# A fourth result buffer in the edge build, with the kept diagonal blocks in WA and the value weights loaded after them

### What does this kernel compute?

```python
def _L0_gnn_ref(x, edge_index, eps, W1, b1, W2, b2, gamma, beta):
    i, j = (edge_index[0], edge_index[1])
    agg = jax.ops.segment_sum(x[j], i, num_segments=x.shape[0])
    h = (1.0 + eps) * x + agg
    h = jax.nn.relu(h @ W1.T + b1)
    h = h @ W2.T + b2
    ...
edge_index = jnp.stack([src, dst])
h = jnp.maximum(_layernorm(x, axis=-1), 0.0)
x = x + _L0_gnn_ref(h, edge_index, ...)
h = jnp.maximum(_layernorm(x, axis=-1), 0.0)
x = x + _L1_gnn_ref(h, src, dst, ...)          # attention over the edges
x = x + _L2_gnn_ref(...)                        # edges weighted by a gate
x = x + _L3_gnn_ref(...)                        # mean over the edges
```

### What was edited?

There are four result buffers of a whole group (columns 0 to 5007 of `X`), so ACT waits for group g-4 instead of g-3, and a semaphore `win_moved3` joins the three (two other semaphores are merged into `rows_io` to make room for it). The kept blocks lie in `WA`, so the value weights are loaded only when the blocks are back (`eps` = 20), and all rows of `x` are loaded right after the build.

```diff
-WB_N = 3
+WB_N = 4
-        self_cols = X[:, :, :].rearrange("p t o -> p (t o)")[:, 3840:3840 + N]
+        self_cols = WA[:, 0:N]
         winbuf = [X[:, :, :]...[:, q * GH * QUART:(q + 1) * GH * QUART] for q in range(WB_N)]
...
-            load_x(0, 7, "x_in")
+            load_x(0, T - 1, "x_in")
+            load_last_x()
             sp.wait_ge(sem("hw"), T)
             sp.wait_ge(sem("l0_w_in"), 32)
+            sp.wait_ge(sem("eps"), 2 * T)
             for p in range(PAIRS):
                 sp.dma_start(wa4[:, :, p * P:(p + 1) * P],
...
-            sp.wait_ge(sem("eps"), 2 * T)
-            load_x(7, T - 1, "x_in")
-            load_last_x()
...
             pool.wait_ge(sem("bc_in"), 48)
-            pool.wait_ge(sem("x_in"), 9 * 16 + 48)
+            pool.wait_ge(sem("x_in"), 9 * 16 + 32)
```

More of the change, by code:

```diff
@@ L307, in load_last_x @@
                 sp.dma_start(X[0:rows(T - 1), T - 1, :], A["x"][(T - 1) * P:N, :]).then_inc(sem("x_in"), 16)
-            sp.dma_start(growI, A["dst_rows"]).then_inc(sem("rows_in"), 16)
-            sp.dma_start(K1[:, :], A["k1"][:, 0:NK1]).then_inc(sem("rows_in"), 16)
+            sp.dma_start(growI, A["dst_rows"]).then_inc(sem("rows_io"), 16)
+            sp.dma_start(K1[:, :], A["k1"][:, 0:NK1]).then_inc(sem("rows_io"), 16)
             load_x(0, 2, "x_in0")
@@ L441, in _ @@
                 sp.wait_ge(sem("out_ready"), t + 1)
-                sp.dma_start(out[t * P:t * P + rows(t), :], X[0:rows(t), t, :]).then_inc(sem("out_done"), 16)
-            sp.wait_ge(sem("out_done"), 16 * T)
+                sp.dma_start(out[t * P:t * P + rows(t), :], X[0:rows(t), t, :]).then_inc(sem("rows_io"), 16)
+            sp.wait_ge(sem("rows_io"), 2 * 16 + 16 * T)
         @block.tensor
@@ L957, in _ @@
             ve.memset(x_sq[:, :], 0.0).then_inc(sem("x_stats_free"), 1)
-            dve.wait_ge(sem("rows_in"), 2 * 16)
+            dve.wait_ge(sem("rows_io"), 2 * 16)
             link(ve.tensor_copy(growF, growI))
```

### What did one profiled run look like?

One profiled execution on the slowest core, in us unless ns is written; L12 is line 12 of the kernel. 1 busy time (PEld: TensorE's weight loads), 2 busy tenths in 40 slices (PEclk: granted clock), 3 DMA queues, 4 the chain that ended last, 5 costly groups with the idle time before them and its releaser, 6 DMA issues.

```text
span 1175.9 us, 16886 instructions
## 1 busy us (share of the span) xinstructions
PE 1067.0 (91%) x5904; PEld 693.7 (59%) x5904; DVE 615.6 (52%) x1823; ACT 441.6 (38%) x757; POOL 145.1 (12%) x172
## 2 busy tenths in 40 slices
PE   4988977789998999899999999999988998899998
PEld 2455655545543455577777777774545896555443
DVE  6889998820486100466666656655368235500132
ACT  4601455420344300565556556552335413510000
POOL 0000000000024100233333100004237012000000
PEclk9999888789999999999999999999998998999999
DMA  5002599981010010545454200035001051000001
GB/s 163 1 0 75 168 238 248 244 261 25 0 61 0 1 36 1 156 133 153 135 152 133 90 1 1 2 111 205 1 1 45 1 181 39 37 1 1 9 36 43
DMA packets 73041, 93.63 MB, mean 80 GB/s; under 512 B 7113, under 2 KB 63120, under 8 KB 72966
## 3 DMA queue, kind: packets, MB, share of 16 engines
q1 hardware_dynamic: 72966, 92.62, 26.9%
HBM read 58.00 MB, written 34.60 MB: 79 GB/s over the span
## 4 chain that ended last, share of the span: by engine, by line
PE 75%; DVE 11%; issue 5%; DMA 4%; ACT 3%; SPq 1%; DVEq 0%; ACTq 0%
PE PS L753 7%; PE PS L585 7%; PE PS L736 7%; PE PS L552 7%; PE PS L903 7%; PE PS L708 7%; PE PS L938 6%; PE PS L679 5%; PE PS L608 5%; PE PS L524 3%; DMA edge_parts<-X 3%; DVE R L1209 2%; PE PS L665 2%; PE PS L865 2%; PE PS L885 2%
## 5 line engine op out<-in xcount | busy, mean ns | idle before, releaser
L552 PE MATMUL PS<-HT,R 125*128 125x313 bf16 x636 | 139.9, 359 | 35.4 <-ACT X L1415 14.8
L1198 DVE CUSTOM_DVE_ANT_0 HT<-PS,CD 128x1250 f32<-128x1250 f32 (+1 forms) x80 | 116.3, 1454 | 66.4 <-issue 66.4
L552 PEld LDWEIGHTS PS<-HT,R 125*128 x636 | 98.3, 172 | 77.1 <-issue 56.8
L736 PE MATMUL PS<-K,HT 128*128 128x128 f32 (+2 forms) x800 | 111.7, 278 | 15.8 <-DVE R L1209 15.0
L1519 ACT ACTIVATE HT<-HT,soft 128x1250 f32<-128x1250 f32 (+1 forms) x80 | 107.1, 1339 | 10.4 <-DVE soft L1201 3.1
L1499 ACT COPY R<-PS 128x512 f32<-128x512 f32 (+1 forms) x120 | 64.8, 575 | 120.1 <-PE PS L736 118.2
L736 PEld LDWEIGHTS PS<-K,HT 128*128 128x128 f32 (+2 forms) x800 | 83.4, 140 | 43.5 <-DVE R L1209 24.2
L1092 DVE TENSOR_SCALAR HT<-BC,HT 125x314 bf16<-125x314 f16 x316 | 92.0, 361 | 19.6 <-PE PS L552 16.9
L708 PE MATMUL PS<-R 64*128 64x512 f32 (+3 forms) x480 | 94.8, 527 | 3.1 <-DVE soft L1198 3.1
L753 PE MATMUL PS<-R 128*64 128x128 f32 (+2 forms) x1600 | 94.3, 273 | 0.0
L1415 ACT COPY X<-PS 128x626 f32<-128x626 f32 x80 | 52.3, 687 | 108.4 <-PE PS L552 81.8
(11 more groups left out here) (214 smaller groups left out, 1401.2 us busy)
## 6 DMA issues: line engine op xcount, KB each, us to landing
edge_parts<-X SPq DMA_DIRECT2D x160, 156.5 KB, 4.9
R<-edge_parts SPq DMA_DIRECT2D x60, 156.5 KB, 2.4
CD<-edge_sums SPq DMA_DIRECT2D x1, 6250.0 KB, 20.6
CD<-edge_parts SPq DMA_DIRECT2D x10, 469.5 KB, 4.7
BC<-edge_parts SPq DMA_DIRECT2D x30, 156.5 KB, 2.4
CD<-edge_parts SPq DMA_DIRECT2D x3, 1565.0 KB, 11.1
edge_sums<-R SPq DMA_DIRECT2D x20, 156.5 KB, 3.0
R<-edge_parts SPq DMA_DIRECT2D x18, 155.5 KB, 2.4
```

Source lines behind the costliest of these rows:

```text
L552: return mm(bank(b0 + h, QUART), stat, hot, start=first, stop=True, skip_group_check=True)
L736: m = nc.tensor.transpose(PS[0:rows(j), o:o + n], Pb[u % 2][a][0:n, j * P:j * P + rows(j)], ident[0:n, 0:n])
L1198: ve.tensor_tensor_reduce(Pb[s][a][0:n], PS[0:n, a * N:(a + 1) * N], cd[0:n, t, :], 1.0, -3e38, ALU.add, ALU.max, soft[0:n, s, a:a + 1]).t ...
```

### How long did it take before?

| | us |
|---|---|
| runs of the kernel | 1176.39, 1178.37, 1178.39 (median 1178.37) |
| the profiled execution, its own time | 1177.67 |
| its span in the profile | 1175.9 |
| PE busy in the span | 1067.0 (91%) |
| DVE busy | 615.6 (52%) |
| ACT busy | 441.6 (38%) |
| edge build, first product to start of the aggregate | 64.0 to 241.4 |
| aggregate | 241.4 to 327.4 |

### Faster or slower?

The kernel needs nearly the same time, 0.44% less.

| | before | after |
|---|---|---|
| median of the runs, us (nine each) | 1177.9 (1175.54 to 1181.1) | 1174.85 (1169.5 to 1176.92) |
| ratio of the runs, 95% interval | | 0.9956 [0.9942, 0.997] |
| profiled span, us | 1175.9 | 1173.8 |
| end of all landings (SP issues the last counts) | 249.60 | 246.28 |
| aggregate starts | 241.44 | 236.51 |

The change is faster by 0.44% (0.3 to 0.6), about 5.2 us by the ratio; the two medians lie 3.05 us apart, and the two profiled executions 2.05 (1177.67 and 1175.62). The forecast was 5.1 us, to 1172.6. The median after, 1174.85, lies inside the stated range (1168.6 to 1176.8), but just above the band with some fill (1170.8 to 1174.5) and next to the 1175.3 of the first rival. So the time alone does not tell the forecast from that rival; the start of the aggregate does: it is 236.51, where the rival has 239.0.

A forecast was written before the change was run, and what follows sets the result against it. The prediction took the edge build's second half as close to transfer-bound, late landings holding ACT, PE and DVE. Shift 2.4 plus fill 2.7 made 5.1 us: 1177.67 to 1172.6 us, range 1168.6 to 1176.8.

The forecast's parts named there:

- the band with some fill: Main forecast for the build: shift plus partly closed transfer gaps, 1170.8 to 1174.5 us, chance 0.55.
- the first rival: Build's transfers are full already, so no gaps close and only the shift counts: 1175.3 us, chance 0.18.
- The bound: Edge build's second half: late landings hold ACT, then PE, then DVE; nearly transfer-bound, 2.69 us a portion.
- The shift: End of the build: with landings unchanged, copies start one group earlier, the last ending at 238.91 instead of 241.34; 2.4 us.
- the fill: Build's second half: one more queued group closes gaps between transfers; 2.7 us, bounds 0 and 4.5.
- SP's wait: At L345 SP stands up to about 2.7 us; 2.8 us free per cycle and 6.7 us queued, so nothing added.
- Slack of the last diagonal: Aggregate's first quarter needs the last counts' diagonal: 6.75 us slack, less the shift's 2.4, leaves 4.35; no new wait.
- The value weights and the rest: Later value weights keep at least 13.3 us; `x` at once, blocks in WA and merged semaphores give nothing.
- Everything after the aggregate has moved by the same amount: Sign of a right forecast: everything behind the aggregate moves as its start does, from 241.44 to 236 to 237 us.
- 2 (the engines don't follow): Build's end: PE still ends the last group at 239.25, so 1.4 us gained, 1176.3 us, chance 0.16.
- 3 (the transfers have room): Build: three buffers limit latency, not rate; DVE sets the pace, its 10.4 us of waits go, 1167.3 us, chance 0.06.
- 4 (SP becomes the bound): At L345 the queue runs dry while SP stands; cycle 15.5 instead of 13.45, about 1187.6 us, chance 0.05.

The follow-up runs named there:

- e7: Three-buffer control e1 with result transfers of 64 instead of 128 partitions, counts loaded as before; ratio 0.9855 [0.9818, 0.9892] against the kernel before.
- e11: Three-buffer control e1 with the counts of tiles 0 to 7 loaded a second time; ratio 1.0136 [1.0101, 1.0171] against the kernel before.
- e4: Four-buffer control e2 with a fifth whole buffer, in HT; ratio 0.9946 [0.9926, 0.9966] against the kernel before.
- e1: Kernel before, three buffers, with a lower bound on the trip count DVE loads for the late one-hots; ratio 1.0006 [0.9988, 1.0025] against the kernel before.
- e2: Changed kernel, four buffers, with the same bounded trip count as e1; ratio 0.9964 [0.9944, 0.9984] against the kernel before.
- e9: Four-buffer control e2 with the fourth buffer used once, for group 36, three buffers until then; ratio 0.9978 [0.9961, 0.9996] against the kernel before.
- e10: Four-buffer control e2 with each load of counts issued two windows later in SP's program; ratio 0.995 [0.9932, 0.9968] against the kernel before.
- e3: Changed kernel with three buffers instead of four, its other moves and the bounded trip count kept; ratio 1.0004 [0.9985, 1.0023] against the kernel before.
- e8: Four-buffer control e2 with the same halved result transfers as e7; ratio 0.986 [0.9823, 0.9898] against the kernel before.
- e12: Four-buffer control e2 with the same second loads of counts as e11; ratio 1.0095 [1.0058, 1.0131] against the kernel before.

### Why was the prediction right, and where it was not?

**The bound.** Right: late landings held ACT, ACT held PE, and PE held DVE, and the landings were late because of the transfers' rate (e7, e11). The landing waits go when data goes, a fifth buffer does not bring the landings forward (e4), and each portion added costs 2.3 to 2.8 us, near the 2.69 of the working.

**The shift** (2.4 us) and **the fill** (2.7, bounds 0 and 4.5). Their sum was met, 4.93 at the aggregate against 5.1. That it was met so closely is luck: by the last counts the terms were off in opposite directions, 3.3 for the fill and 1.6 for the shift, and the same change gave 3.74 in e1 and e2. In the pair before and after, the third of the last copies starts at about 235.2 without a wait, so group 35 landed by then, at least 2.5 us earlier than the 237.68 of the earlier trace rows; by the last counts the fill is 249.60 - 246.28 = 3.3. That leaves 1.6 to 2.4 for the shift; there DVE and PE, not a landing, set the end. In e1 and e2, with slower transfers, the shift is 3.06 and the fill 0.68 by the landing of group 35, or 1.5 and 2.2 by the last one. The shift alone is shown by e9 (2.6 us, 0.5 to 4.6), the absence of further fill by e4. Read alike, by the last landing, the shift is 1.6 and 1.5 in the two pairs and the fill 3.3 and 2.2: the term that varies is the fill. Its upper bound came from a ratio of shares, and the share is no measure of the rate: it rose by 7% (0.97 to 1.04), the rate by 6%, in e1 and e2 by 6% and 3% (0.99 to 1.05, 233 to 240 GB/s), and in the kernel with five buffers it stood at 1.05 with 244.

**SP's wait.** It was put at up to a portion in each cycle, covered by what is queued. It was 5.1 us in all, and e10, which removes most of it, cannot be told from the other four-buffer kernels; its interval leaves room for 1 to 3 us.

**Slack of the last diagonal.** 6.15 us were left instead of 4.35; the aggregate ran longer at half the clock at its start and gave back 1.1 there, and the shift was smaller. No new wait, as forecast. The value weights and the rest: no wait, and e3 shows their sum to be nothing.

**What failed.** "Everything after the aggregate has moved by the same amount": in the profiled execution it moved by 3.8, then by 1.6 to 2.1, by the clock at the two places. The prediction named the clock at the start of the aggregate as something that would make it wrong; it did not look at the attention, where the same wait of 3.15 us is followed by either level. In e1 and e2 all of it moved together.

**The rivals.** 1 (transfers full, fill 0): wrong for the fourth buffer, whose landings came 0.7 to 3.3 us earlier by the landing and the pair that is read, right for the fifth. 2 (the engines don't follow): its sign appeared, the last copies of the profile after wait for PE, but at 232.7 and not at 239.3, since the engines had followed. 3 (the transfers have room): lighter transfers are worth more than the 10.4 us of its working, 17 us in e7, but its condition did not hold: 12 waits remained at 257 GB/s. The Trainium skill (DMA: Bandwidth & Descriptors, Where 436 GB/s comes from) puts the limit of one core's transfers with device memory at about 358 GB/s; no run here came past 257 in the build from 150 to 242 us, even with a portion more waiting in every cycle (e11: 230 GB/s at a share of 1.03). But the reason that the prediction gave, short rows, is not shown and probably wrong: at the attention the loads of the same planes in pieces of the same 156.5 KB run at 371 GB/s at a share of 1.06 (window 476 to 480 after), a little above the Trainium skill's figure, so that the measurement counts. The rule on repeated gaps (the Trainium skill, Perfetto Trace Analysis, Optimization Strategy) was half true: a buffer did shorten PE's gaps, but from 35.4 to 29.3 us only. 4 (SP becomes the bound): SP's waits were 5.1 us, not tens.

### What carries over to other kernels?

Where a store loop is near its transfer rate, as here, a further buffer gave two different things: it closed gaps in the transfers, once, and it let the last work start up to a portion earlier, as long as the engines that feed it had waits to give up. Read the first from the time at which everything has landed and the second from the distance between that and the start of the next stage, and keep to one landing, as another splits the same sum otherwise; the share of the DMA engines is no rate, as shares of 0.97 to 1.05 went with 217 to 257 GB/s here. To know whether rate or latency holds such a loop, add one portion to each cycle, or one buffer more, and look at the cycle and the last landing; halving the data shows what the transfers cost in all.

### What did the runs show that was not expected?

The time of the kernel before differs between groups of runs (medians of 1177.9 to 1189.7 us), and the difference of the two profiles at hand lies in the build alone: the aggregate of e1 starts 6.1 us later than before, at 247.54 instead of 241.44, and its span is 6.1 us longer. The rate in the same stretch was 243 GB/s before, 233 in e1 and 217 in e9, at shares of 0.97 to 0.99. The groups e1 to e8 and e9 to e12 ran on two different chips, and the chip of the first pair is not on record; whether the chip is the reason that the same transfers ran at other rates, no run here tells.

At a share of 1.04 to 1.06 the DMA engines moved 257 GB/s in the build, which mostly stores results, and 371 GB/s in the window 476 to 480 after, which only loads (nine transfers of the weight parts issued from 474.1 to 478.6 us, and no store). The pieces have the same size, 156.5 KB. Whether the direction or the place of the rows in device memory makes the difference was not tried.

The same wait of 3.15 us at the start of the attention is followed by the full clock in some of the profiles and by half in others, and the 12 products behind it then take 3.34 to 4.54 us instead of 2.37. A difference of 1 to 2 us between two single profiles of this kernel can be that alone. What decides it was not tried.
